# Products of two heads in one matmul, and softmax denominators summed by GpSimd and VectorE, in the first cross-attention of a perceiver block

**Profiler page.** One profiled execution on the slowest core, in us unless ns is written; L12 is line 12 of the kernel. 1 busy time (PEld: TensorE's weight loads), 2 busy tenths in 40 slices (PEclk: granted clock), 3 DMA queues, 4 the chain that ended last, 5 costly groups with the idle time before them and its releaser, 6 DMA issues.

```text
span 941.4 us, 27833 instructions
## 1 busy us (share of the span) xinstructions
PE 885.4 (94%) x11562; PEld 591.3 (63%) x11562; DVE 395.7 (42%) x877; ACT 445.7 (47%) x826; POOL 34.3 (4%) x56
## 2 busy tenths in 40 slices
PE   6999996999999899999999999999999997679998
PEld 4788885677766545566666566666666565465555
DVE  3666665345444543323233232323232231565444
ACT  2777772223222333655566555665656555252111
POOL 0111110000000000000000000000000000300000
PEclk9999997999999899999999999999999999699999
DMA  4333332111116100234332433324332424001221
GB/s 131 63 63 63 63 66 87 39 51 45 45 69 193 34 0 1 48 63 80 61 64 61 75 76 53 75 58 81 68 60 58 75 36 111 1 1 42 93 67 40
DMA packets 57707, 57.80 MB, mean 61 GB/s; under 512 B 13716, under 2 KB 53652, under 8 KB 56468
## 3 DMA queue, kind: packets, MB, share of 16 engines
q1 hardware_dynamic: 57620, 56.49, 26.6%
HBM read 41.95 MB, written 0.52 MB: 45 GB/s over the span
## 4 chain that ended last, share of the span: by engine, by line
PE 80%; ACT 5%; DVE 5%; DMA 5%; issue 3%; SPq 2%; DVEq 0%
PE banks L1044 10%; PE banks L985 8%; PE banks L1012 7%; PE banks L1059 6%; PE banks L800 6%; PE banks L869 6%; DMA qaT<-r_heads 4%; ACT wa L1430 3%; PE banks L846 3%; PE banks L817 3%; PE banks L876 3%; PE banks L752 3%; PE banks L926 2%; PE banks L694 2%; PE banks L703 2%
## 5 line engine op out<-in xcount | busy, mean ns | idle before, releaser
L1430 ACT ACTIVATE wa<-banks 128x1024 f32<-128x1024 f32 x192 | 186.1, 1021 | 129.5 <-PE banks L1044 129.5
L1044 PE MATMUL banks<-q1bd,k1n 32*128 32x256 f32 (+1 forms) x1664 | 118.7, 399 | 9.2 <-ACT wa L1430 5.3
L1012 PE MATMUL banks<-w,big 128*32 128x256 f32 x1664 | 109.3, 381 | 0.0
L985 PE MATMUL banks<-big,w 128*32 128x384 f32 (+1 forms) x1024 | 102.5, 518 | 0.0
L1059 PE MATMUL banks<-wa,big 128*32 128x128 f32 x3072 | 101.5, 273 | 0.0
L1059 PEld LDWEIGHTS banks<-wa,big 128*32 128x32 f32 x3072 | 87.5, 110 | 15.3 <-issue 1.0
L1044 PEld LDWEIGHTS banks<-q1bd,k1n 32*128 32x128 f32 (+1 forms) x1664 | 73.8, 180 | 33.5 <-ACT wa L1430 12.9
L1012 PEld LDWEIGHTS banks<-w,big 128*32 128x32 f32 x1664 | 50.0, 110 | 58.3 <-issue 37.6
L1840 DVE COPY big<-banks 128x256 f32<-128x256 f32 x100 | 42.4, 424 | 100.6 <-PE banks L1012 99.8
L869 PE MATMUL banks<-xnT,ffn_w 128*128 128x512 f32 x136 | 61.0, 602 | 0.0
L800 PE MATMUL banks<-xnT,wa 128*128 128x512 f32 x128 | 58.6, 612 | 0.8 <-ACT xnT L1292 0.8
(11 more groups left out here) (287 smaller groups left out, 1249.7 us busy)
## 6 DMA issues: line engine op xcount, KB each, us to landing
big<-in_ctxT SPq DMA_DIRECT2D x24, 384.0 KB, 4.7
qaT<-r_heads SPq DMA_DIRECT2D x96, 96.0 KB, 3.3
wa<-in_wa SPq DMA_DIRECT2D x8, 1024.0 KB, 4.9
ffn_w<-in_gu SPq DMA_DIRECT2D x17, 256.0 KB, 2.8
big<-in_ctxT SPq DMA_DIRECT2D x8, 512.0 KB, 4.7
qaT<-r_heads SPq DMA_DIRECT2D x28, 128.0 KB, 4.0
ctx_k<-in_ctxT SPq DMA_DIRECT2D x27, 128.0 KB, 2.0
ctx_v<-in_ctxT SPq DMA_DIRECT2D x26, 128.0 KB, 2.0
```

What stands on the lines that cost most here:

```text
L985: mm = pe.matmul(key_bank(n, m)[own, 0:w], w1[:, 1, c, m * P + q * QR:m * P + (q + 1) * QR], ctxc[j][:, :, c, :], start=(c == 0), stop=(c ...
L1012: mm = pe.matmul(value_bank(b, t)[own], ctxc[j][:, t - CHUNK[j], c, own], w1[:, 2, c, :], start=(c == 0), stop=(c == DC - 1), skip_group_c ...
L1044: mm = pe.matmul(bank[4 + q][0:keys, m * 256:(m + 1) * 256], k1n[j % 2][own, m, o:o + keys], q1bd[u][own, m, :, :].rearrange("p h q -> p ( ...
L1430: act.activation(p1_half(t, m)[0:keys, :], pair[2 + m][0:keys, :], ACT.Exp, scale=HD1 ** -0.5).then_inc(p1_ready, 1)
```

**Starting point.**

- median of 3 runs: 941.88 us (941.0 to 943.59)
- the profiled execution: 943.21 us, its span 941.4 us
- TensorE matmul busy: 885.4 us, 94% of the span
- VectorE, ScalarE, GpSimd busy: 395.7, 445.7, 34.3 us
- mean granted TensorE clock: 0.978 of full speed

**Computes.**

```python
x = rmsnorm(hidden_states, norm_w)
q = (x @ wq.T).reshape(B, L, NH, HD)              # B 8, L 64, NH 16, HD 16
k = (memory_tokens @ wk.T).reshape(B, M, NH, HD)  # M 1601
v = (memory_tokens @ wv.T).reshape(B, M, NH, HD)
attn = jnp.einsum('blhd,bmhd->bhlm', q, k) * scale
attn = jnp.where(memory_mask[:, None, None, :], attn, -jnp.inf)
attn = jax.nn.softmax(attn, axis=-1)
attn = jnp.nan_to_num(attn, nan=0.0)
out = jnp.einsum('bhlm,bmhd->blhd', attn, v).reshape(B, L, C)
out = out @ wo.T
gate = jax.nn.sigmoid(x @ wg.T)
return gate * out
```

**Change tried.** The values are held without ones. The product of a pair of heads is one matmul of 128 moving columns (both heads' probabilities against both heads' values), 8 per tile in place of 32 of 64 columns; of its result only the two diagonal blocks are used, which VectorE adds in two instructions of 64 partitions each in place of one of 128. GpSimd adds the halves of each row of probabilities twice, 128 elements to 64 to 32; VectorE reduces the remaining 32 to one, and scales and adds the running denominator `l_run` in two small instructions, each followed by a wait for its end. VectorE waits for GpSimd's sums before it overwrites the probabilities. ScalarE copies the values in one instruction in place of two. In the self-attention a semaphore of its own is replaced by VectorE's general one, with the same wait.

```diff
+        v0n = v0[:].rearrange("p g h j -> p (g h j)")[:, 0:D]
+        l_half = sb("l_half", [P, G0, S])
+        l_quarter = sb("l_quarter", [P, G0, S // 2])
+        l_tile = sb("l_tile", [P, G0])
+        l_run = sb("l_run", [P, B, G0])
+        l_summed = sem("l_summed")
...
                     for m in range(DC):
-                        for h in range(2):
-                            for q in range(4):
-                                g = q * DC + m
-                                mm = pe.matmul(bank[3][q * QR:(q + 1) * QR, (2 * m + h) * S:(2 * m + h + 1) * S], v0[:, g, h, :],
-                                               probs0T[:, g, h * S:(h + 1) * S], start=True, stop=True, skip_group_check=True)
+                        for q in range(4):
+                            mm = pe.matmul(bank[3][q * QR:(q + 1) * QR, m * P:(m + 1) * P], v0n[:, m * P + q * QR:m * P + (q + 1) * QR],
+                                           probs0T[:, q * DC + m, :], start=True, stop=True, skip_group_check=True)
                     mm.then_inc(attended, 1)
...
                 def copy_v(i):
                     act.wait_ge(v0_projected, i + 1)
                     act.wait_ge(attended, i + 1)
-                    for m in range(DC):
-                        c = act.activation(v0[:, :, :, 0:HD0].rearrange("p (q m) h j -> p m q h j", m=DC)[:, m],
-                                           bank[1][:, m * P:(m + 1) * P].rearrange("p (q h j) -> p q h j", q=4, h=2), ACT.Copy)
-                    c.then_inc(v0_ready, 1)
+                    act.activation(v0n, bank[1][:, 0:D], ACT.Copy).then_inc(v0_ready, 1)
...
                     b = batch_of(i + 1)
                     pool.wait_ge(scored, i + 1)
                     queries(b)
+                    for h in range(2):
+                        own = slice(4 * h, 4 * h + 4)
+                        pool.wait_ge(exped, 2 * i + h + 1)
+                        pool.tensor_tensor(l_half[:, own, :], probs0[:, own, 0:S], probs0[:, own, S:P], ALU.add).then_inc(l_summed, 1)
+                    pool.wait_ge(l_summed, 3 * i + 2)
+                    pool.wait_ge(o_scaled, i + 1)
+                    pool.tensor_tensor(l_quarter[:], l_half[:, :, 0:S // 2], l_half[:, :, S // 2:S], ALU.add).then_inc(l_summed, 1)
+                    pool.wait_ge(l_summed, 3 * i + 3)
...
                     for h in range(2):
                         own = slice(4 * h, 4 * h + 4)
+                        if not first:
+                            v.wait_ge(l_summed, 3 * i + h - 2)
                         v.tensor_tensor(probs0[:, own, :].rearrange("p (q m) k -> p q m k", m=DC), raw[:, 2 * h:2 * h + 2],
...
+                def sums_of(b):
+                    return l_run[:, bass.ds(b, 1), :].rearrange("p o g -> p (o g)")
+
                 def add_products(i, b):
-                    o = rows_of(b)
                     v.wait_ge(o_turned, i + 1)
-                    v.tensor_tensor(o, o, bank[2][:, 0:2 * P].rearrange("p (m q j) -> p m q j", m=DC, q=4)[:, :, :, 0:HD0 + 1], ALU.add)\
-                     .then_inc(o_added, 1)
+                    for h in range(2):
+                        own = slice(h * S, (h + 1) * S)
+                        oh = rows_of(b, own)[:, :, :, 0:HD0]
+                        ins = v.tensor_tensor(oh, oh, bank[2][own, 0:2 * P].rearrange("p (m q h j) -> p m q h j", m=DC, q=4, h=2)[:, :, :, h, :],
+                                              ALU.add)
+                    ins.then_inc(o_added, 1)
...
                     v.wait_ge(o_added, i + 2)
-                    v.tensor_tensor(o, o, alpha[:].rearrange("p (q m) -> p m q", m=DC).unsqueeze(3).broadcast_to([P, DC, 4, HD0 + 1]),
+                    v.wait_ge(l_summed, 3 * i + 3)
+                    v.tensor_reduce(l_tile[:], l_quarter[:], AX.X, ALU.add)
+                    steps(v.tensor_tensor(sums_of(b), sums_of(b), alpha[:], ALU.mult))
+                    v.tensor_tensor(o[:, :, :, 0:HD0], o[:, :, :, 0:HD0],
+                                    alpha[:].rearrange("p (q m) -> p m q", m=DC).unsqueeze(3).broadcast_to([P, DC, 4, HD0]),
                                     ALU.mult).then_inc(o_scaled, 1)
+                    steps(v.tensor_tensor(sums_of(b), sums_of(b), l_tile[:], ALU.add))
                     steps.leave(began, 1)
...
-                chain(v.tensor_scalar(l_inv[:].rearrange("p b (m q) -> p b m q", m=DC), o_run[:, :, :, :, HD0], 1e-30, None, ALU.max))
+                chain(v.tensor_scalar(l_inv[:].rearrange("p b (m q) -> p b m q", m=DC), l_run[:].rearrange("p b (q m) -> p b m q", m=DC),
+                                      1e-30, None, ALU.max))
```

More of the change, by code:

```diff
@@ L270, in build @@
         a_normed = sem("a_normed")
-        a_summed = sem("a_summed")
         a_turned = sem("a_turned")
@@ L1657, in begin @@
                 v.memset(m_run[:], NEG)
-                v.memset(v0[:, :, :, HD0:], 1.0)
+                v.memset(l_run[:], 0.0)
                 chain(v.memset(o_run[:], 0.0))
@@ L1717, in shift, with rows_of @@
                     v.tensor_tensor(m_old, m_old, m_tile[:], ALU.max).then_inc(step_ready, 1)
-                def rows_of(b):
-                    return o_run[:, bass.ds(b, 1), :, :, :].rearrange("p o m q j -> p (o m) q j")
+                def rows_of(b, own=slice(0, P)):
+                    return o_run[own, bass.ds(b, 1), :, :, :].rearrange("p o m q j -> p (o m) q j")
+                def sums_of(b):
+                    return l_run[:, bass.ds(b, 1), :].rearrange("p o g -> p (o g)")
                 def add_products(i, b):
-                    o = rows_of(b)
                     v.wait_ge(o_turned, i + 1)
-                    v.tensor_tensor(o, o, bank[2][:, 0:2 * P].rearrange("p (m q j) -> p m q j", m=DC, q=4)[:, :, :, 0:HD0 + 1], ALU.add)\
-                     .then_inc(o_added, 1)
+                    for h in range(2):
[4 more added lines that the diff above has]
+                    ins.then_inc(o_added, 1)
                 highest(0)
@@ L1732, in l0_xattn @@
                 with v.Fori(0, n_tiles) as i:
-                    PER_TILE = 1
+                    PER_TILE = 3
                     began = steps.enter(i, PER_TILE)
@@ L1772, in l0_attn @@
             def l0_attn():
-                PER_PAIR = 2
+                PER_PAIR = 4
                 def pairs(i, last):
@@ L1786, in pairs @@
                             v.wait_ge(a_exped, 2 * n + u + 1)
-                            v.reciprocal(suma[:, u, :], suma[:, u, :]).then_inc(a_summed, 1)
-                            v.wait_ge(a_summed, 2 * n + u + 1)
+                            chain(v.reciprocal(suma[:, u, :], suma[:, u, :]))
                             v.tensor_tensor(pa[:, u, :, :], pa[:, u, :, :],
```

**After the run.** New time over old: 1.0415, so slower.

The changed kernel takes 981.5 us (median of 4 runs, 980.74 to 982.16) against 942.7 us before in the same comparison: a ratio of 1.0415, 95% interval 1.0394 to 1.0435, 39 us slower. The forecast was 951.5 us with a range up to 959 us: the direction was right, but the forecast rise of about 10 us is a quarter of what came.

The account below looks back on a forecast made before the run. The prediction took VectorE to become the tile loop's bound in place of TensorE: a turn of 5.1 to 5.3 us against 4.75, 9 to 13 us more over 24 turns, the rest unchanged, giving 951.5 us, range 942 to 959 us.

Parts of the forecast that it names:

- The bound moves from TensorE to VectorE: Loop over 25 tiles: VectorE's longer turn replaces TensorE's as the bound, 0.35 to 0.55 us more in each turn.
- The forecast turn: VectorE's turn in the tile loop of the changed kernel, put at 5.1 to 5.3 us against 4.75 us before.
- VectorE's turn before was taken as 4.06 us, with 0.69 us to spare: Tile loop before: VectorE needs 4.06 us from maximum to end of scaling and waits 0.69 us for TensorE.
- 1.0 to 1.3 us were added for the new work: VectorE's ordered tail in each tile turn: new instructions and waits for its own end add 1.0 to 1.3 us.
- The terms given for it: VectorE's tail: half addition 0.2 us, reduction 0.35, two small instructions 0.1 each, each wait for its end 0.1 to 0.15.
- GpSimd is early enough and its work costs nothing: Tile loop: three more GpSimd instructions at 0.61 us each, 2.5 us a turn, early enough for the probabilities' overwriting.
- TensorE saves 0.32 us a turn in the products: Tile loop: products fall from 0.58 to about 0.26 us, TensorE's turn to 4.43 us, 8 us in all.
- The estimate of 33 ns each: Length of each new-shape matmul, from the later cross-attention's 101.5/3072; eight in a tile turn take about 0.26 us.
- The strongest other way: Tile loop: VectorE's small instructions overlap, its turn stays under 4.43 us, TensorE's saving counts fully: 934 us; faster given 0.13.

**Why the prediction was right in direction and wrong in size.**

**The main cause.** VectorE works through its instructions of a turn in a fixed order. This ordered turn grew from about 4.3 us, just below TensorE's 4.75 us, to 6.3 us and became the bound of the loop. Without any sums of probabilities, on either engine, the changed kernel took 954.2 us in place of 981.5; with VectorE's second addition and the waits for GpSimd gone as well, 933.0 us, 10 us under the 942.7 us of before. So all of the 39 us hang on what VectorE does in a turn. TensorE's granted clock, lower in 14 of 24 turns of the changed kernel, does not make them: those turns last 6.42 us in the mean, the others 6.43 us.

Two rows of the kernel before give the first distances of VectorE's turn:

```profile
121.99 1.22 DVE L1700 TENSOR_REDUCE m_tile<-banks 128x8 f32<-128x1024 f32 x1 [0.69 <-PE banks L722]
123.67 0.17 DVE L1706 TENSOR_TENSOR m_new<-m_run,m_tile 128x8 f32<-128x8 f32 x1 [0.45 <-DVE m_tile L1700]
```

Set beside each other, starts of instructions in the two timelines show the growth. The 4.32 us of before is an estimate of what VectorE's turn would be if TensorE never held it up: the sum of four distances of its timeline (1.68, 0.29, 1.36, 0.43 us) and 0.56 us from the scaling to the next maximum, taken from the changed kernel without sums:

| stretch of VectorE's turn | before | after | more |
|---|---|---|---|
| maximum to its follower | 1.68 | 1.97 | 0.29 |
| follower to subtraction | 0.29 | 0.40 | 0.11 |
| subtraction to addition | 1.36 | 1.36 | 0 |
| addition (two halves) and the wait behind it | 0.43 | 0.70 | 0.27 |
| reduction of the sums | - | 0.34 | 0.34 |
| scaling of `l_run` and the wait for its end | - | 0.62 | 0.62 |
| last scaling to the next maximum, with the addition to `l_run` | 0.56 | 0.93 | 0.37 |
| turn | 4.32 | 6.32 | 2.00 |

**The bound moves from TensorE to VectorE: right.** In the changed kernel TensorE's first matmul of a turn idles 1.94 us and is released by VectorE's subtraction. The forecast turn was 5.1 to 5.3 us, the usual one measured is 6.32 us (6.43 in the mean): the length of VectorE's new turn is the step that failed, in both of its terms, the turn of before and what is added to it.

**VectorE's turn before was taken as 4.06 us, with 0.69 us to spare: too low.** The 0.69 us of idle time were not all spare. Behind the last scaling the sequencer still goes through the end of the loop and its register work before the next maximum starts; in the changed kernel without sums, where this stands in the chain of waits, scaling to maximum took 0.56 us, not the 0.30 us of the scaling alone. That is 0.26 us of the miss.

**1.0 to 1.3 us were added for the new work: 2.0 us came.** The terms given for it (0.2, 0.35, twice 0.1 and twice 0.1 to 0.15 us) add up to 0.95 to 1.05 us only; the rest of the range has no term. The reduction was as estimated, 0.34 us to the start of the next instruction. The second half of the addition was estimated at 0.2 us and brought 0.27 us with its waits. The rest of the miss is in terms that were too small or not there:
- The small scaling of `l_run`, estimated at 0.1 us, took 0.48 us: GpSimd was adding at that time, and the scaling ended when GpSimd did (127.99 and 127.97 us). Without GpSimd's sums it took 0.16 us. The Trainium skill, page "SBUF — State Buffer", section "SBUF: two separate sides", states this as an exclusive lock of a port pair, held for the whole instruction, between a VectorE instruction with two SBUF inputs and a GpSimd instruction that reads SBUF. This case's trace agrees: the scaling has two such inputs, and the reduction, which has one, took 0.42 us with GpSimd's sums and without them.
- The register loads of VectorE's sequencer stand between the maximum and its follower, and had no term. One of them took 0.60 us in place of 0.30. With one load a turn in place of three the changed kernel took 960.4 us, 21 us less, with all data instructions in place. What makes one of them slow is the copy of a mask row that is under way at that time: the changed kernel without sums took 954.2 us, and 944.6 us (one run) without that copy as well.
- The waits for the ends of the two small instructions keep the sequencer from going through the end of the loop ahead of time. Placed later, they gave back 8 us (973.4 us).

The parts do not add up singly: placed later, the waits gained 0.27 us at the end of the turn, and in the turn looked at a register load behind the maximum then took 0.99 us in place of 0.60.

**GpSimd is early enough and its work costs nothing: half right.** VectorE was never waiting for its sums in the changed kernel, though its additions took 0.73 us each and not the 0.61 us taken for them. But it held up the small scaling: 7.5 us of the 39 (974.0 us without its sums).

**TensorE saves 0.32 us a turn in the products: nearly the right size, by luck.** The eight new products took 0.57 us, the same as the sixteen old ones at 0.58. The estimate of 33 ns each mistook trace records for matmuls, two of which stand for each of these float32 matmuls; with two records each, eight come to 0.53 us, a saving of 0.05 us. With VectorE's work put back to that of before, a turn fell from 4.75 to 4.51 us all the same and the kernel to 933.0 us, by a shorter gap behind the products (0.27 to 0.15 us) and shorter scores (0.60 to 0.49 us). Why these are shorter stays open: half as many instructions for TensorE's sequencer, the values copied in one piece, and an earlier landing of the mask row's copy, which the next turn's first weight load waits for, were not separated.

**The strongest other way, 934 us if VectorE stays under TensorE,** named the right condition: 933 us is what came when VectorE's turn was put back. The condition did not hold, and that the figure fits so well shares the luck of the 0.32 us.

**What to carry to other kernels.**

Before work is moved to an engine that is "idle for 0.7 us a turn", its turn has to be added up with its sequencer: register loads, waits for its own end and the end of the loop take time as instructions do, and in them VectorE's data path idled 1.8 of 6.3 us here. Idle time ahead of an instruction is spare only as far as the engine could have issued it earlier. A small instruction followed by a wait for its end costs more than its length: the addition of 0.16 us at the end of the turn took 0.72 us to the start of the next instruction. Two register loads fewer gave back more here (21 us) than placing the waits later (8 us) or taking GpSimd's sums away (7.5 us).

**What the runs showed of the hardware that was not expected.**

- A load of a register from SBUF by VectorE's sequencer took 0.30 us, and 0.56 to 0.99 us in the turns looked at when it met the copy of a mask row, a 32 KB transfer between SBUF and SBUF that reads one partition 128 times. In the changed kernel without sums, all 77 loads took 0.30 to 0.32 us once that copy was left out, and the turn was 0.54 us shorter. In the kernel before, the slow one (0.56 us, the row below) started with the subtraction already under way and cost nothing, since TensorE was the bound; in the slower turn it fell behind the maximum, between it and its follower.

```profile
L1692 DVEq TENSOR_LOAD <-plan x1: 561/561/561, 124.2 to 124.2; - x1
```

- GpSimd's additions of 256 elements took 0.73 us each, against 0.61 us for its multiplication of the same size, and a VectorE instruction of 128 elements with two inputs in SBUF that started meanwhile took 0.81 us in place of 0.29.
